# Batched 512x512 products: the first matrix's T transposed on TensorE, block by block, and the second T loaded ahead of its x

### What is the reference?

```python
# x: (16, 512, 512), itok: (16,) in 1..98, T: (100, 512, 512)
def reference(x, itok, T):
    return x + jnp.einsum('bij,bjk->bik', T[itok - 1], x)
```

### What does the change do?

T of matrix 0 is loaded as four blocks of natural rows (2 KB a row) instead of one. GpSimd adds the identity to each block's diagonal part, which VectorE did for block 0 before. TensorE transposes block r + 1 into PSUM between its products of block r; ScalarE and VectorE make hi and lo from PSUM. VectorE's transposes and identity additions of blocks 1 to 3 of matrix 0 are gone. T of matrix 1 is issued before x of matrix 1, and T of matrix 2 no longer waits for a free slot.

```diff
-        T0_rows = sb("T0_rows", [P, D], F32)
-        Tt0_ps = acc_ps[1][0][:].rearrange("p (c m) -> p c m", c=C)
+        T0_rows = sb("T0_rows", [P, C, D], F32)
+        Tt0_ps = [acc_ps[1][r][:].rearrange("p (c m) -> p c m", c=C) for r in range(C)]
...
+            pool.wait_ge(identity_ready, 1)
+            for r in range(C):
+                pool.wait_ge(T0_loaded[r], MOVED)
+                own = T0_rows[:, r, r * P:(r + 1) * P]
+                nc.gpsimd.tensor_tensor(own, own, identity[:], ALU.add).then_inc(T0_ready, 1)
...
-            def reload(b, s):
+            def reload(b, s, used_before=True):
...
-                sp.wait_ge(transposed, (b - 1) * C - 1)
+                if used_before:
+                    sp.wait_ge(transposed, (b - 2) * C)
                 load_T(t, s)
...
-            sp.dma_start(T0_rows[:], T[t, 0:P].rearrange("o m j -> (o m) j")).then_inc(T0_loaded, 16)
-            load_x0(sp, 1, x_loaded[0])
-            for g in range(G):
-                sp.dma_start(T_sb[0][lanes(g), C:], T_cols[t, g, :, C:].rearrange("o a h n -> (o a) h n")
-                             ).then_inc(T_loaded[0], 16)
+            for r in range(C):
+                sp.dma_start(T0_rows[:, r], T[t, r * P:(r + 1) * P].rearrange("o m j -> (o m) j")
+                             ).then_inc(T0_loaded[r], 16)
+                if r == 0:
+                    load_x0(sp, 1, x_loaded[0])
+            load_T(picked(1), 1)
             load_x(1, 1)
-            load_T(picked(1), 1)
-            reload(2, 0)
+            reload(2, 0, used_before=False)
...
+            def transpose_T0(r):
+
+                pe.wait_ge(T0_ready, r + 1)
+                for c in range(C):
+                    last = nc.tensor.transpose(Tt0_ps[r][:, c], T0_rows[:, r, c::C], identity[:])
+                last.then_inc(Tt_ready, 1)
+
+            def first_stage():
+
+                for half in range(HALVES):
+                    cs = range(half * HC, (half + 1) * HC)
+                    if half == 0:
+                        pe.wait_ge(Tt_hi_ready, 1)
+                    pe.wait_ge(x_hi_ready, half + 1)
+                    for c in cs:
+                        product(0, 0, c, Tt_hi, x_hi, first=(c == 0))
+                    if half == 1:
+                        transpose_T0(1)
+                    pe.wait_ge(Tt_lo_ready, 1)
+                    for c in cs:
+                        product(0, 0, c, Tt_lo, x_hi)
+                    pe.wait_ge(x_lo_ready, half + 1)
+                    for c in cs:
+                        last = product(0, 0, c, Tt_hi, x_lo, last=(c == C - 1))
+                last.then_inc(multiplied, 1)
+                for r in range(1, C):
+                    pe.wait_ge(Tt_hi_ready, r + 1)
+                    for c in range(C):
+                        product(0, r, c, Tt_hi, x_hi, first=(c == 0))
+                        product(0, r, c, Tt_hi, x_lo)
+                    if r + 1 < C:
+                        transpose_T0(r + 1)
+                    pe.wait_ge(Tt_lo_ready, r + 1)
+                    for c in range(C):
+                        last = product(0, r, c, Tt_lo, x_hi, last=(c == C - 1))
+                    last.then_inc(multiplied, 1)
...
-            pe.wait_ge(T0_ready, 1)
-            for c in range(C):
-                last = nc.tensor.transpose(Tt0_ps[:, c], T0_rows[:, c::C], identity[:])
-            last.then_inc(Tt_ready, 1)
+            transpose_T0(0)
             warm_up(KEEP_WARM)
-            with pe.Fori(0, TURNS + 1) as turn:
+            first_stage()
+            stage(1, 1)
+            with pe.Fori(1, TURNS + 1) as turn:
...
-            round_T(0, 0, 0, from_sb=False)
-            for r in range(1, C):
-                round_T(0, 0, r)
+            for r in range(C):
+                round_T(0, 0, r, from_sb=False)
             round_T(1, 1, 0)
...
-            dve.wait_ge(T0_loaded, MOVED)
-            nc.vector.tensor_tensor(T0_rows[:, 0:P], T0_rows[:, 0:P], identity[:], ALU.add).then_inc(T0_ready, 1)
             rest_of_x(0, 0, 0)
...
-            dve.wait_ge(T_loaded[0], T_MOVED)
             for r in range(1, C):
-                transpose(0, r)
-                add_identity(0, r)
-                if r > 1:
-                    rest_of_T(0, 0, r - 1)
-            rest_of_T(0, 0, C - 1)
+                rest_of_T(0, 0, r, from_sb=False)
             with dve.Fori(0, TURNS) as turn:
                 for s in range(SLOTS):
-                    stage(turn * SLOTS + s + 1, 1 - s, turn + 1 + s)
+                    stage(turn * SLOTS + s + 1, 1 - s, turn + 1)
             stage(B - 1, 1, TURNS + 1)
```

More of the change, by code:

```diff
@@ L100, in cond_resid_kernel @@
         y_stored = [sem(f"y_stored{s}") for s in range(SLOTS)]
-        T0_loaded = sem("T0_loaded")
+        T0_loaded = [sem(f"T0_loaded{r}") for r in range(C)]
         T0_ready = sem("T0_ready")
@@ L248, in round_T @@
                 act.wait_ge(Tt_ready, b * C + r + 1)
-                nc.scalar.copy(Tt_hi[s][:, r], Tt_sb[:, r] if from_sb else Tt0_ps).then_inc(Tt_hi_ready, 1)
+                nc.scalar.copy(Tt_hi[s][:, r], Tt_sb[:, r] if from_sb else Tt0_ps[r]).then_inc(Tt_hi_ready, 1)
             def take(b, s, r):
@@ L298, in add_identity @@
             def add_identity(b, r):
-                dve.wait_ge(transposed, b * C + r)
+                dve.wait_ge(transposed, (b - 1) * C + r + 1)
                 block = Tt_sb[lanes(r), r]
@@ L318, in rest_of_T @@
                 dve.wait_ge(Tt_hi_ready, b * C + r + 1)
-                whole = Tt_sb[:, r] if from_sb else Tt0_ps
+                whole = Tt_sb[:, r] if from_sb else Tt0_ps[r]
                 nc.vector.tensor_tensor(Tt_lo[s][:, r], whole, Tt_hi[s][:, r].bitcast(F32),
```

### What did one profiled run look like?

How to read it: one execution, slowest core, us unless ns; L and a number is a source line. 1 busy time by engine, 2 the same in 40 slices (tenths; PEclk the granted TensorE clock), 3 DMA queues, 4 the chain that set the end, 5 groups by cost and what they waited for, 6 DMA issues and landing times.

```text
span 204.8 us, 2792 instructions
## 1 busy us (share of the span) xinstructions
PE 189.5 (93%) x796; PEld 150.1 (73%) x796; DVE 166.5 (81%) x224; ACT 100.8 (49%) x160; POOL 0.7 (0%) x6
## 2 busy tenths in 40 slices
PE   7559968999899999999999999999999999999993
PEld 6346836878688787878787787878787887878782
DVE  0249398998989898998989898989989898989910
ACT  3202173635637374636547274736456373746361
POOL 1000000000000000000000000000000000000000
PEclk9757979999999999999999999999999999999999
DMA  3999983999989899999989999999999898942346
GB/s 111 248 284 171 279 130 89 276 276 290 295 272 248 298 226 298 269 269 301 295 263 259 303 232 315 246 268 299 286 284 294 276 246 309 234 188 94 111 183 226
DMA packets 44372, 50.38 MB, mean 246 GB/s; under 512 B 1616, under 2 KB 33872, under 8 KB 42448
## 3 DMA queue, kind: packets, MB, share of 16 engines
q1 hardware_dynamic: 44224, 49.81, 90.6%
q10 hardware_dynamic: 144, 0.52, 0.8%
HBM read 33.55 MB, written 16.78 MB: 246 GB/s over the span
## 4 chain that ended last, share of the span: by engine, by line
DVE 44%; issue 22%; ACT 16%; SPq 6%; DMA 6%; PE 4%; ACTq 1%; DVEq 1%
DVE Tt_sb L294 23%; DVE x_lo L313 11%; DVE Tt_sb L307 8%; ACT x_hi L244 7%; DMA T_sb<-in_L_cond_T_dram 6%; ACT Tt_hi L249 5%; PE acc_ps L192 4%; ACT y_sb L254 4%; SPq L134 3%; DVE Tt_lo L320 2%; SPq L167 1%; SPq L143 1%; DVEq L354 0%; ACTq L282 0%; ACTq L248 0%
## 5 line engine op out<-in xcount | busy, mean ns | idle before, releaser
L192 PE MATMUL acc_ps<-x_lo,Tt_hi 128*128 128x512 f32 x256 | 97.8, 403 | 3.8 <-DVE x_lo L313 3.8
L192 PE MATMUL acc_ps<-x_hi,Tt_hi 128*128 128x512 f32 x256 | 96.9, 400 | 2.3 <-ACT x_hi L244 1.9
L249 ACT CAST Tt_hi<-Tt_sb 128x512 fp32r<-128x512 f32 x63 | 39.2, 622 | 92.2 <-DVE Tt_sb L307 92.2
L192 PE MATMUL acc_ps<-x_hi,Tt_lo 128*128 128x512 f32 x256 | 72.6, 396 | 2.8 <-DVE Tt_lo L320 2.8
L294 DVE STREAM_TRANSPOSE Tt_sb<-T_sb 128x512 f32<-128x512 f32 x63 | 68.5, 1088 | 5.1 <-DMA T_sb<-in_L_cond_T_dram 4.8
L192 PEld LDWEIGHTS acc_ps<-x_lo,Tt_hi 128*128 128x128 f32 x256 | 47.7, 191 | 19.8 <-DVE x_lo L313 10.6
L192 PEld LDWEIGHTS acc_ps<-x_hi,Tt_lo 128*128 128x128 f32 x256 | 49.0, 192 | 13.9 <-DVE Tt_lo L320 3.5
L192 PEld LDWEIGHTS acc_ps<-x_hi,Tt_hi 128*128 128x128 f32 x256 | 48.7, 191 | 13.9 <-ACT x_hi L244 2.6
L320 DVE TENSOR_TENSOR Tt_lo<-Tt_sb,Tt_hi 128x512 fp32r<-128x512 f32 x63 | 41.5, 660 | 10.4 <-ACT Tt_hi L249 10.3
L313 DVE TENSOR_TENSOR x_lo<-x_sb,x_hi 128x1024 fp32r<-128x1024 f32 x32 | 39.2, 1225 | 2.3
L254 ACT COPY y_sb<-acc_ps 128x512 f32<-128x512 f32 x64 | 36.8, 581 | 3.8 <-PE acc_ps L192 3.8
(11 more groups left out here) (6 smaller groups left out, 0.9 us busy)
## 6 DMA issues: line engine op xcount, KB each, us to landing
x_sb<-in_x_dram SPq DMA_DIRECT2D x15, 1024.0 KB, 5.6
T_sb<-in_L_cond_T_dram SPq DMA_DIRECT2D x60, 256.0 KB, 6.7
out_dram<-y_sb SPq DMA_DIRECT2D x15, 1024.0 KB, 6.8
out_dram<-y_sb SPq DMA_DIRECT2D x4, 256.0 KB, 3.7
T_sb<-in_L_cond_T_dram SPq DMA_DIRECT2D x4, 192.0 KB, 5.7
x_sb<-in_x_dram ACTq DMA_DIRECT2D x1, 512.0 KB, 3.8
x_sb<-in_x_dram SPq DMA_DIRECT2D x1, 512.0 KB, 6.7
T_rows<-in_L_cond_T_dram SPq DMA_DIRECT2D x1, 256.0 KB, 2.6
```

What stands on the lines that cost most here:

```text
L192: return nc.tensor.matmul(acc_ps[s][r][:], T_part[s][:, r, c], x_part[s][:, c], start=first, stop=last)
L249: nc.scalar.copy(Tt_hi[s][:, r], Tt_sb[:, r] if from_sb else Tt0_ps).then_inc(Tt_hi_ready, 1)
```

### What were the times without the change?

| what | value |
|---|---|
| time, median of three runs | 203.05 us (202.55 to 205.07) |
| span of the profiled execution | 204.8 us |
| PE / VectorE / ScalarE busy | 93% / 81% / 49% |
| chain that ended last: VectorE / issue / ScalarE / PE | 44% / 22% / 16% / 4% |
| start to start of neighbouring products, granted clock 1.00 | 0.227 us |
| TensorE's granted clock, 8 to 16 us / 16 to 20 us / 20 to 28 us | 0.50 / 0.74 / 1.00 |
| VectorE's subtraction Tt_lo from PSUM, mean | 0.683 us |
| last product of matrix 0 starts, first of matrix 1 starts | about 25.8, 28.07 us |
| HBM rate over the span | 246 GB/s |

### Faster or slower?

Change in run time: -0.73%.

| | before | after |
|---|---|---|
| median (20 runs each) | 203.13 us | 201.81 us |
| range | 202.16 to 205.63 | 201.0 to 204.05 |
| ratio, 95% interval | 1 | 0.9927 [0.9903, 0.9951] |
| span of the profiled execution | 204.8 us | 199.8 us |
| PE / VectorE / ScalarE busy | 93 / 81 / 49% | 94 / 81 / 51% |

The change gains 0.73% (0.49 to 0.97%). The ratio and its interval leave out the executions in the chip's slower state, so the ratio is not quite the quotient of the two medians (0.9935). The two spans differ by 5.0 us and the medians by 1.3 only: the profiled execution of before was a long one (204.8, where a median one has about 203.13 - 1.8 = 201.3; the time lies 1.8 us above the span in every execution). A trace of an execution of 202.12 us (span 200.3) stands with the experiments.

A forecast was written before the change was run, and what follows sets the result against it. VectorE's pace of 11.39 us a matrix was taken to bound the kernel from its matrix 1 start: 25.2 instead of 24.93, +0.3 us. A possibly earlier landing of matrix 0's x took the forecast to 202.9 us, range 200.6 to 204.8.

The forecast's parts named there:

- a sum of +0.3 us: VectorE's start on matrix 1 at 25.2 instead of 24.93, with the tail untouched: +0.3 us.
- half a microsecond of hope: Start of the kernel: x's second half of matrix 0 may land before 11.09, moving the start earlier; likeliest case 202.9 us.
- VectorE's first transpose for matrix 1 fixes the end: From its first transpose for matrix 1, VectorE keeps 11.39 us a matrix, so only when that starts counts.
- Where the start stands: VectorE's first transpose for matrix 1 was put at 25.2 us after the change, instead of 24.93 before.
- Four new transposes in block 0: TensorE, block 0 of matrix 0: about 0.15 us each at full clock, twice that at half clock; block 0 ends at 18.1.
- The steps behind block 0: Products and transposes from 18.1 to 23.9, then ScalarE's cast 0.59 and VectorE's subtraction 0.68; matrix 1 starts at 25.2.
- Which wait takes over: Before matrix 1, VectorE's 3.11 us wait for T goes; its last rest of matrix 0's T hangs on TensorE.
- the VectorE work saved: Matrix 0: 3 x 1.09 us of transposes and 3 x 0.38 of additions leave VectorE where it would otherwise have waited.
- The way to slower: Rows of T late or half clock through block 1, 2.4 us more, inherited by VectorE's chain: 205.5 us.

### Why the prediction held its range and missed the gain

Measured: 203.13 us before and 201.81 after, ratio 0.9927 [0.9903, 0.9951]. The forecast was 202.9 us with a range of 200.6 to 204.8: practically no change, from a sum of +0.3 us and half a microsecond of hope. The time lies in the range, but a gain of 1.3 us that stands clear of the noise was forecast as none.

**The main cause.** In the kernel before, VectorE, whose pace sets the whole rest, waited at the seam of matrices 0 and 1 for T of matrix 1: 1.42 us in an execution of 202.12 us, 3.11 and 3.50 us in two longer ones, in which the last quarter of that transfer took 11.3 us from issue to landing instead of 7.3. After the change VectorE doesn't wait for it: it had landed by 15.9, and VectorE began matrix 1 at 20.38. Either half of the change removes the wait alone, and the halves don't add up: with only the order of the two loads changed the kernel took 200.81 us, with only the new path of matrix 0 (the order undone) 201.57 us, with both together 201.81 us.

The start is not earlier by the whole wait, since VectorE's own work for matrix 0 now ends later. It was done at 19.07 in the quick execution of before; in the changed kernel it is ready for matrix 1 at 20.38, 0.11 us ahead of the 20.49 at which the wait ended. At the medians the starts can be worked out as 203.13 - 1.8 - 179.8 = 21.5 and 201.81 - 1.8 - 179.4 = 20.6 (estimates; the last terms are in the table below). That is 0.9 of the 1.3 us gained; the other 0.4 lies behind the start.

**VectorE's first transpose for matrix 1 fixes the end: right but for 0.4 us.** The forecast said that VectorE keeps its pace of 11.39 us a matrix from there on, that only this start counts, and that nothing behind it changes. Eight traces, start and span in us:

| kernel | VectorE starts matrix 1 | span | difference |
|---|---|---|---|
| before, long execution | 24.93 | 204.8 | 179.9 |
| before, a second long one | 24.64 | 204.4 | 179.8 |
| before, quick execution (202.12 us) | 20.49 | 200.3 | 179.8 |
| order of the loads alone | 18.88 | 198.7 | 179.8 |
| changed, order undone | 20.40 | 199.8 | 179.4 |
| changed | 20.38 | 199.8 | 179.4 |
| changed, VectorE adds block 0's identity | 19.69 | 199.2 | 179.5 |
| changed, transposes ahead of hi products | 18.51 | 197.9 | 179.4 |

The start varies by 6.4 us and the difference by 0.5, but not at random: it is 179.8 to 179.9 with the old path of matrix 0 and 179.4 to 179.5 with the new one. Of that, 0.33 us is one interval. From matrix 2's first transpose to matrix 3's VectorE takes 11.70 to 11.73 us in the four traces of the old path, with an idle 0.25 to 0.26 us released by nothing that the profile shows ("issue"), and 11.37 to 11.39 us in the four of the new one. The quick execution of before, then the changed kernel:

```profile
31.76 1.07 DVE L294 STREAM_TRANSPOSE Tt_sb<-T_sb 128x512 f32<-128x512 f32 x1
...
43.49 1.08 DVE L294 STREAM_TRANSPOSE Tt_sb<-T_sb 128x512 f32<-128x512 f32 x1 [0.26 <-issue]
```

```profile
31.65 1.08 DVE L333 STREAM_TRANSPOSE Tt_sb<-T_sb 128x512 f32<-128x512 f32 x1
...
43.04 1.08 DVE L333 STREAM_TRANSPOSE Tt_sb<-T_sb 128x512 f32<-128x512 f32 x1
```

What is behind this idle stretch stays open. It is about a quarter of the gain.

**Where the start stands: wrong, in both kernels.** The forecast compared 24.93 before with 25.2 after, where the medians have about 21.5 and 20.6. Both of its starts came from one trace of a long execution (span 204.8). The 24.93 was set by the late landing of T of matrix 1. The 25.2 was counted on from the end of block 0 on TensorE, and that is the step that failed: forecast 18.1, measured about 13.3, where block 1 starts without a pause. In the long trace block 0 had ended at 17.1, with the second half of x of matrix 0 landed at 11.06 and a granted clock of 0.50 from 8 to 16 us. In the quick execution of before x's half landed at 8.81 and block 0 ended at 12.7 (block 1 starts at 14.69 after 1.96 us idle). Four new transposes in block 0 were priced at the half clock, at 0.3 us each, which would give 18.3 rather than 18.1; they took 0.47 us in all on the chain, at full clock. The steps behind block 0 were sized well as a sum: forecast from its end to VectorE's start 7.1 us (25.2 - 18.1), measured 7.0 (20.38 - 13.34).

**Why the range held: in part luck.** The two starts were too late by 3.4 and 4.6 us, and only the difference between the two errors, 1.2 us, reaches the forecast. The half microsecond of gain that the forecast did hope for was to come from an earlier landing of x's second half, once x of matrix 1 is no longer issued ahead. With the order undone in the changed kernel that half landed at 8.58 instead of 8.35, and VectorE's start moved by 0.02 us (20.40 and 20.38).

**Which wait takes over: right in kind.** The forecast said that VectorE's work for matrix 0 would now hang on TensorE's transposes and that the DMA wait would go. The chain of waits after shows just that: four transposes, twelve products, three times over, then ScalarE's cast of 0.60 us. With the transposes of blocks 2 and 3 issued ahead of the eight hi products instead of behind them the kernel took 199.53 us, with the start 1.87 us earlier. In the traces that place alone costs more than the whole change gains (1.87 against 1.3 us).

**A term that was left out: GpSimd's addition.** The forecast had no price for moving block 0's identity from VectorE (0.29 us) to GpSimd. It took 1.04 us, and TensorE waited 1.50 us for it. With that one addition back on VectorE TensorE waited 0.74 us, the start came at 19.69 instead of 20.38, and the kernel took 201.07 us (ratio to before 0.9933 [0.988, 0.9985]; the changed kernel's is 0.9927). In that trace TensorE was also at the full level from its first transposes on, while in the changed kernel's it was at the half level until about 10.7, so the 0.69 us are not the addition's alone.

**What became of the VectorE work saved.** The three transposes (1.09 us each) and three additions (0.38 us each) of matrix 0 are gone, 4.4 us of VectorE's time. None of it is seen in the end, as forecast: VectorE waits for ScalarE's casts of T instead (2.33, 2.59 and 2.57 us). The kernel with the old path and only the new order of loads starts matrix 1 at 18.88, 1.5 us before the changed one.

**The way to slower** (late rows of T, or the half clock through block 1: 205.5 us) did not happen in the profiled execution. The last rows of T landed at 10.87 and TensorE never waited for them; the products of block 1 start 0.23 us apart, the distance at full clock. The half level lasted through most of block 0 only, until about 10.7, although the windows print 1.00 there. In 7 of the 20 executions of the changed kernel the mean granted clock was 0.983 to 0.990; their median is 202.17 us, that of the 13 others 201.59 us. Where in those seven the clock was low is not on record. That the changed kernel's times spread less (201.0 to 202.4 but for one at 204.05; before, 202.16 to 205.63) fits a start that no longer waits for T of matrix 1; this was not tested by itself.

### What carries over to other kernels?

Where one engine keeps a fixed pace to the end, put the start of that pace beside the span for every trace: here their difference stayed within 0.5 us while the start moved by 6.4, and each edit could be judged by one row. What is left of the difference deserves a look as well: here it held 0.3 to 0.4 us of a gain of 1.3. Before a wait is priced from one trace, set that execution's time beside the median: this one was 3.5 us long, and its wait was 3.11 us where a quick execution had 1.42. Compare a printed clock with the distance between neighbouring products, too: 1.00 stood over products 0.43 us apart that take 0.23 at full clock. Two edits that remove the same wait are worth it once; run each alone, since one may carry a cost (here TensorE in the chain and the slower addition) that the other doesn't.

### What did the hardware show unexpectedly?

GpSimd's addition of 128x128 took 0.46 us when it started while VectorE subtracted Tt_hi from PSUM (at 9.36 us), and far longer when it started while VectorE subtracted x_hi from x_sb, both in SBUF. Timeline of the changed kernel:

```profile
5.65 1.23 DVE L352 TENSOR_TENSOR x_lo<-x_sb,x_hi 128x1024 fp32r<-128x1024 f32 x1 [5.65 <-ACT x_hi L284]
6.15 1.04 POOL L133 TENSOR_TENSOR T_rows<-T_rows,identity 128x128 f32<-128x128 f32 x1 [4.68 <-DMA T_rows<-in_L_cond_T_dram]
...
9.36 0.46 POOL L133 TENSOR_TENSOR T_rows<-T_rows,identity 128x128 f32<-128x128 f32 x1 [2.17 <-DMA T_rows<-in_L_cond_T_dram]
9.63 1.26 DVE L352 TENSOR_TENSOR x_lo<-x_sb,x_hi 128x1024 fp32r<-128x1024 f32 x1
...
10.02 1.61 POOL L133 TENSOR_TENSOR T_rows<-T_rows,identity 128x128 f32<-128x128 f32 x2 [0.20 <-DMA T_rows<-in_L_cond_T_dram]
```

VectorE ends at 6.88 and GpSimd at 7.19, 0.31 us later. With the order undone the ends are 6.90 and 7.21, with the transposes ahead 6.78 and 7.09, while GpSimd's start was 5.92 and 6.26: the addition's end follows the end of VectorE's subtraction by 0.31 us, whenever it started. The same holds during VectorE's second subtraction: of the two additions from 10.02 on, the first ends at 11.21, 0.32 us after VectorE's 10.89, and the second takes 0.45. In the four traces of the changed kernel and its variants seven additions began behind such a subtraction; they took 0.83 to 1.33 us and all ended 0.31 to 0.32 us after it. It looks like an instruction that can't do its work until VectorE's is over; no run took the subtraction away to prove it. The Trainium skill, "SBUF — State Buffer", section "SBUF: two separate sides", says that VectorE and GpSimd share one port pair as an "exclusive lock", not a bandwidth split, also for a VectorE operation with two SBUF inputs against a GpSimd operation that reads SBUF. The seven additions, which read SBUF and each started after VectorE, agree.

The Trainium skill, "GPSIMD Engine Reference", section "Engine selection", advises VectorE for elementwise work and puts two-input operations on GpSimd at about twice the time. The rows here agree in direction: 0.46 us against VectorE's 0.29 for the same addition, 1.6 times, and 3.6 times (1.04) behind VectorE's subtraction.
